# A decoder block's top-k search in whole numbers on two engines, with its last normalisation and its first loads regrouped

## The chip, the cores and the metric

The kernel runs on one core of a Trainium2 chip. The metric is device microseconds of one execution, as the median of several runs. In the text PE is the matmul engine, DVE the vector engine, ACT the scalar engine, POOL GpSimd and SP the engine that issues most DMAs.

## The reference, cut to what matters

One decoder layer over 2 x 1024 tokens of width 256, in three residual blocks, each followed by a layer normalisation: a linear recurrence with a gate, a cross-attention over 64 context rows, and a mixture of 8 experts in which every expert takes its own top 256 of all 2048 tokens.

```python
x = _layernorm(x + _L0_attn_ref(x, ...))
x = _layernorm(x + _L0_xattn_ref(x, ctx_1024, ctx_1024, ...))
x = _layernorm(x + _L0_ffn_ref(x, ...))
...
    k = n_tok // E                                  # 2048 // 8 = 256
    Sm = jax.nn.softmax(xf @ Wr + br, axis=-1)
    G_t, idx_t = jax.lax.top_k(Sm.T, k)             # per expert: its 256 best tokens
    tokens = xf[idx_t.T]
    mid = jax.nn.silu(jnp.einsum('keh,ehf->kef', tokens, W_up[group]) + bu)
    out = jnp.einsum('kef,efh->keh', mid, W_down) + b_down
    y = jnp.zeros_like(xf).at[idx].add(G[..., None] * out)
```

## The kernel before, in words

The program is written by hand, engine by engine, with explicit semaphores. Each engine runs its own list in order; the order of the attention units is a table of lags, and nothing is planned at run time.

**Start.** SP issues the first of four loads of `x` (512 KB each), then three small loads (`ab_s` twice, `PW`, 16 KB each), then the other three loads of `x`. ACT's queue issues `win_s` and `b_in_c`. PE transposes the first block of `x`, then `ab_s` into bank 6, then the second block of `x`, whose first half also goes to bank 6: it waits until DVE has copied `mx_s` out of there (L1470), which DVE does behind its two `XL` copies of the first block.

**Search.** After the router's softmax (`S2`), PE transposes the scores so that a partition holds 128 tokens of one expert (16 partitions to an expert). To find each expert's 256th score, 15 rounds (`ROUNDS`) settle two bits of the score's bit pattern each. In a round DVE counts, for three candidates, how many of the 128 scores reach them (L1736: one instruction and one read of its accumulator per candidate), PE adds the counts over the 16 partitions (L1371, a matmul with three columns), and DVE keeps the best candidate reached (L1746 and L1749), while the four next ones were made ahead (L1741). Then follow the threshold, the slots and the token indices (L1751 to L1804), and POOL's gathers (L788), which wait for the indices.

**Beside the search.** SP loads weights of experts (`WUR`, `WDR`) and stores the rows for scatter and gather. ACT spreads the token numbers (`token_b`, L969) and rounds the first weights to their high part (`up_high`, L987; `down_high`, L977 and L978), each as one piece right after the load; POOL makes the low parts (L764 to L776), and SP loads the next weights into the freed buffers. ACT then loads the table for Silu (L996) and waits for the first expert's tokens.

**Last normalisation.** Once the last scatter has landed, SP loads the summed rows `Y` in eight loads of two tiles. DVE takes statistics of 16 tiles in four groups of four (L1861, L1612), POOL makes the reciprocal deviation of a group (L733, L734), DVE the shift (L1869). ACT normalises three tiles of each group (L886), DVE the fourth (L1872). SP stores two tiles at a time (L646).

## Time and profile before

| | us |
|---|---|
| runs before: median (lowest to highest of 3) | 329.38 (328.53 to 329.5) |
| profiled execution: own time | 328.89 |
| profiled execution: span of the trace | 327.0 |
| last normalisation, from the first statistics to the end | 313.07 to 327.0 |

The busy shares over the span are PE 73%, DVE 57%, ACT 45% and POOL 46%; the chain that ended last is 61% PE, 19% DVE and 7% ACT. The profile lists instructions with start and duration, what an engine's idle time ended on, and the chain of work that ended last. The 1.9 us between the span and the execution's own time lie outside the trace.

### The profile page before, as it was taken

What the parts mean: (1) busy time and instruction counts of PE and PEld (TensorE: products, weight loads), DVE (VectorE), ACT (ScalarE), POOL (GpSimd) and SP (SyncE); (2) the same over time, 40 slices, a digit from 0 to 9 for tenths busy, and PEclk for the clock granted to TensorE, in tenths of its full rate; (3) what the DMA queues carried; (4) which work ended last, traced back from release to release, by engine and by line L of the source; (5) the groups of instructions that cost most, each with busy time, mean ns of one, the idle gap of its engine ahead of it and who ended that gap; (6) DMA issues with size and microseconds to landing.
All of it is one profiled execution on the core that took longest, in us unless ns stands there. A gap on an engine that the chain in (4) does not pass through costs nothing.

```text
span 327.0 us, 4803 instructions
## 1 busy us (share of the span) xinstructions
PE 239.5 (73%) x1543; PEld 190.3 (58%) x1543; DVE 186.7 (57%) x592; ACT 146.6 (45%) x277; POOL 151.6 (46%) x205
## 2 busy tenths in 40 slices
PE   2988997899878889999995310127789999999200
PEld 2754544656444757999993100023789999999100
DVE  2445355667784657856675477782144455864163
ACT  3462310544384735565322361300357887874015
POOL 6396511552525302555222079103779795343333
PEclk9999999999999999999998555555799999999755
DMA  6931031008073653720000499801433836543286
GB/s 195 305 47 34 1 77 23 1 0 185 8 152 91 125 119 68 174 48 2 1 2 1 113 361 414 309 1 33 108 110 99 226 56 137 130 48 35 32 257 257
DMA packets 33691, 35.84 MB, mean 110 GB/s; under 512 B 10371, under 2 KB 25987, under 8 KB 33411
## 3 DMA queue, kind: packets, MB, share of 16 engines
q1 hardware_dynamic: 30242, 31.21, 34.1%
q0 software_dynamic: 3072, 4.26, 7.9%
q8 instruction: 13, 0.21, 0.3%
q10 hardware_dynamic: 352, 0.07, 0.1%
q14 instruction: 12, 0.09, 0.1%
HBM read 18.16 MB, written 8.45 MB: 81 GB/s over the span
## 4 chain that ended last, share of the span: by engine, by line
PE 61%; DVE 19%; ACT 7%; issue 5%; DMA 4%; POOL 3%; SPq 0%; ACTq 0%; DVEq 0%; POOLq 0%
PE bank L1055 13%; PE bank L1285 8%; PE bank L1440 7%; PE bank L1235 4%; DVE junk L1736 4%; PE bank L1272 3%; PE bank L1140 3%; PE bank L1218 2%; PE bank L1204 2%; PE bank L1248 2%; PE bank L1090 2%; ACT bank L1007 2%; PE bank L1149 2%; DMA Y<-summed_rows 1%; POOL rstd L734 1%
## 5 line engine op out<-in xcount | busy, mean ns | idle before, releaser
L733 POOL TENSOR_SCALAR var_eps<-mean_var 128x1 f32<-128x1 f32 (+1 forms) x36 | 8.6, 238 | 89.5 <-DVE mean_var L1612 89.5
L799 POOL DMA_INDIRECT summed_rows<-OUT,idx x16 | 25.6, 1598 | 23.4 <-DMA summed_rows<-OUT,idx 12.3
L1285 PEld LDWEIGHTS bank<-VB,PT 128*128 128x128 f32 x256 | 32.4, 192 | 1.9 <-issue 0.4
L1285 PE MATMUL bank<-VB,PT 128*128 128x34 f32 x256 | 31.2, 268 | 0.0
L1055 PE MATMUL bank<-FTH,WUH 128*128 128x256 f32 x96 | 28.4, 295 | 2.7 <-DVE FTL L1844 2.7
L1055 PE MATMUL bank<-FTL,WUH 128*128 128x256 f32 x96 | 27.5, 286 | 0.0
L1055 PE MATMUL bank<-FTH,WUL 128*128 128x256 f32 x96 | 27.5, 286 | 0.0
L788 POOL DMA_INDIRECT XG<-routed_rows,idx x16 | 15.5, 967 | 23.5 <-DVE idx L1804 18.9
L1619 DVE TENSOR_REDUCE NMF<-bank 128x8 f32<-128x512 f32 x32 | 21.8, 681 | 7.6 <-PE bank L1248 7.5
L1007 ACT ACTIVATE bank<-bank,b_up_c 128x256 f32<-128x256 f32 (+1 forms) x48 | 19.5, 446 | 13.4 <-PE bank L1055 13.4
L1440 PE MATMUL bank<-WDH,MH 128*128 128x256 f32 x80 | 23.1, 288 | 1.3 <-DVE ML L1828 1.3
L734 POOL TENSOR_TENSOR rstd<-var_eps,neg_half 128x1 f32<-128x1 f32 (+1 forms) x36 | 22.4, 623 | 3.0
L1440 PE MATMUL bank<-WDH,ML 128*128 128x256 f32 x80 | 22.6, 282 | 0.0
L1440 PE MATMUL bank<-WDL,MH 128*128 128x256 f32 x80 | 22.6, 282 | 0.0
L1824 DVE TENSOR_TENSOR ML<-bank,MH 128x512 fp32r<-128x512 f32 x16 | 11.0, 689 | 20.2 <-ACT MH L1013 20.1
L900 ACT ACTIVATE PT<-bank 128x512 f32<-128x512 f32 x32 | 18.6, 596 | 8.3 <-PE bank L1272 8.2
L1055 PEld LDWEIGHTS bank<-FTH,WUH 128*128 128x128 f32 x96 | 18.9, 197 | 3.1 <-issue 1.9
L1371 PE MATMUL bank<-cnt,same_expert 128*128 128x3 bf16 x15 | 2.5, 164 | 23.6 <-DVE junk L1736 23.6
L1055 PEld LDWEIGHTS bank<-FTL,WUH 128*128 128x128 f32 x96 | 18.9, 197 | 0.0
L1055 PEld LDWEIGHTS bank<-FTH,WUL 128*128 128x128 f32 x96 | 18.8, 196 | 0.0
L1272 PE MATMUL bank<-QS,KS 128*128 128x512 f32 x32 | 14.9, 466 | 3.8 <-DVE QL L1696 2.2
L1218 PE MATMUL bank<-WOUT,G 128*128 128x256 f32 x64 | 16.3, 382 | 1.7 <-DVE X L1602 1.7
(287 smaller groups left out, 699.3 us busy)
## 6 DMA issues: line engine op xcount, KB each, us to landing
WDR<-in_L_ffn_W_down SPq DMA_DIRECT2D x8, 640.0 KB
QS<-QH SPq DMA_DIRECT2D x32, 128.0 KB, 3.1
WUR<-in_L_ffn_W_up SPq DMA_DIRECT2D x4, 682.0 KB, 5.2
routed_rows<-X SPq DMA_DIRECT2D x2, 1056.0 KB, 10.4
X<-in_x SPq DMA_DIRECT2D x4, 512.0 KB, 5.7
QS<-QL SPq DMA_DIRECT2D x16, 128.0 KB, 3.0
summed_rows<-X SPq DMA_DIRECT2D x2, 1024.0 KB, 9.1
Y<-summed_rows SPq DMA_DIRECT2D x8, 256.0 KB, 4.9
```

Source lines behind the costliest of these rows:

```text
L734: pool.tensor_tensor(rstd[:, at], var_eps[:, at], neg_half[:, 0:width], ALU.pow).then_inc(ln_pool, 1)
L788: pool.indirect_dma_start(XG[:, s, :], None, routed, bass.IndirectOffsetOnAxis(ap=idx[:, s:s + 1].bitcast(U32), axis=0)).then_inc(gathered ...
L799: pool.indirect_dma_start(summed, bass.IndirectOffsetOnAxis(ap=idx[:, 2 * e + h:2 * e + h + 1].bitcast(U32), axis=0), OUT[:, (2 * e + h) % ...
L900: act.activation(PT[m % 2][:, j, :], bank_of(("sc", m, j))[:], ACT.Exp, scale=SCALE)\
L1007: last = act.activation(mid[0:w, i], mid[0:w, i], ACT.Silu, bias=b_up_c[0:w, g, f:f + 1])
L1055: last = pe.matmul(o, a, b, start=(n == 0), stop=(n == 3 * len(pairs) - 1))
L1218: last = pe.matmul(o[:, 0:D], G[:, n, c, s * P:(s + 1) * P], WOUT[:, c, :], start=(c == 0), stop=(c == KC - 1))
L1235: last = pe.matmul(o[:, :], WQ[:, k, c * P:(c + 1) * P], X1[n][:, k], start=(k == 0), stop=(k == KC - 1))
L1272: pe.matmul(o[:, :], KS[:, j, m // 2, :], QS[:, r, j, :], start=True, stop=True)\
L1285: last = pe.matmul(o[:, j * 34:(j + 1) * 34], PT[m % 2][:, j, s * P:(s + 1) * P], VB[:, m // 2, j].rearrange("p h d -> p (h d)"), start=Tr ...
L1440: pe.matmul(o[:, 0:D], a[:, e % 4, f, cols], b[:, e % 3, f], start=(f == 0 and k == 0), stop=False)
L1619: dve.tensor_reduce(NMF[:, t % 2, c * half:(c + 1) * half], bank_of(name)[:].rearrange("p (h k) -> p h k", k=SE), AX.X, ALU.max, negate=Tr ...
```

## The change

**Search.** The scores' bit patterns are split into an upper and a lower half, which become whole numbers in fp32 (`HV`, then `XV`): seven rounds on the upper half, eight on the lower. DVE counts two candidates; the third is counted by ACT as a sum of signs (`ACT.Sign` with a bias per partition and an accumulator output), and a matmul with a constant (`low_count`) turns that sum into a count. `follow` is four sums instead of sixteen ORs. After the totals, DVE counts how many candidates are reached (`over`) and adds that many steps. A copy from PSUM into `junk_f` is put into each round from the third on. ACT's weight pieces and token numbers are cut into twelve parts and issued one in each of rounds 2 to 13 (`beside`), behind that round's count.

**Last normalisation.** Five groups of 4, 4, 4, 2 and 2 tiles; ACT normalises tiles 0 to 11, DVE 12 to 15; nine loads, the first two with one tile each.

**Start.** The four loads of `x` stand in a row on SP; the three small loads go to ACT's queue, around `win_s`.

```diff
+    HIGH_ROUNDS = 7
...
-        y_in = [sem(f"y_in{q}") for q in range(NT // 2)]
+        LAST_GROUPS = ((0, 4), (4, 4), (8, 4), (12, 2), (14, 2))
+        LAST_BY_ACT = 3
+        LOADS = ((0, 1), (1, 1)) + tuple((t, 2) for t in range(2, NT, 2))
+        load_of = [n for n, (_, count) in enumerate(LOADS) for _ in range(count)]
+        y_in = [sem(f"y_in{n}") for n in range(len(LOADS))]
...
                 sp.dma_start(X[:, TPB * n:TPB * (n + 1), 0:D], xr[:, b, j0:j0 + TPB, :]).then_inc(x_in[n], 16)
-                if n == 0:
-                    sp.dma_start(ab_s[0:NS, :], a_mat).then_inc(ab_in, 16)
-                    sp.dma_start(ab_s[NS:P, :], b_mat).then_inc(ab_in, 16)
-                    sp.dma_start(PW[:, 1, :], a_mat).then_inc(ab_in, 16)
...
-            for q in range(NT // 2):
-                sp.dma_start(Y[:, 2 * q:2 * q + 2, :], ys[:, 2 * q:2 * q + 2, :]).then_inc(y_in[q], 16)
+            for n, (t, count) in enumerate(LOADS):
+                sp.dma_start(Y[:, t:t + count, :], ys[:, t:t + count, :]).then_inc(y_in[n], 16)
...
-                sp.wait_ge(ln3_out, 3 * (q // 2) + 2 if q % 2 == 0 else 3 * (q // 2) + 3)
-                if q % 2:
-                    sp.wait_ge(ln3_out_dve, q // 2 + 1)
+                by_act = LAST_GROUPS[LAST_BY_ACT][0]
+                if 2 * q < by_act:
+                    sp.wait_ge(ln3_out, 2 * q + 2)
+                else:
+                    sp.wait_ge(ln3_out_dve, 2 * q + 2 - by_act)
...
-            for q in range(NT // 4):
-                scale(2 * NT + 4 * q, 4, shifted=False)
+            for t, count in LAST_GROUPS:
+                scale(2 * NT + t, count, shifted=False)
...
             with nc.allow_non_contiguous_dma(reason="short bias columns"):
+                act.dma_start(ab_s[0:NS, :], a_mat).then_inc(ab_in, 16)
+                act.dma_start(ab_s[NS:P, :], b_mat).then_inc(ab_in, 16)
                 act.wait_ge(win_zero, 1)
                 act.dma_start(win_s[:, :, NS:P], w_in.rearrange("(c p) n -> p c n", p=P)).then_inc(win_in, 16)
+                act.dma_start(PW[:, 1, :], a_mat).then_inc(ab_in, 16)
                 act.dma_start(b_in_c[NS:P, :], b_in.rearrange("(p a) -> p a", a=1)).then_inc(b_in_in, 16)
...
-
-            act.activation(token_b[:], token_f[:].unsqueeze(2).to_broadcast([P, NT, P]), ACT.Copy).then_inc(step_made, 1)
+            act.activation(warm[:], half_mask[:, 0:1], ACT.Sign)
             act.wait_ge(s2_made, 1)
             act.activation(X[:, :, D:RW], S2[:], ACT.Copy).then_inc(routed_made, 1)
...
+            def down_high(e, part=None):
+                if part in (None, 0):
+                    act.wait_ge(wd_in[e % 2], 80 * (e // 2 + 1))
+                    if e >= 3:
+                        wait_filled(act, ("dn", e - 3, 1))
+                for p, (f, n) in enumerate(((0, 2), (2, 2), (4, 1)) if part is not None else ((0, FC - 1),)):
+                    if part in (None, p):
+                        act.activation(WDH[:, e % 3, f:f + n], WDR[:, e % 2, f:f + n], ACT.Copy)
+                if part in (None, 2):
+                    act.activation(WDH[:, e % 3, FC - 1], WDR[:, e % 2, FC - 1], ACT.Identity,
+                                   bias=stack_one[:, 1:2], scale=stack_sign[:, 1:2]).then_inc(wd_hi, 1)
...
+                    last = act.activation(WUH[:, g % 2, part], WUR[:, g % 2, part], ACT.Copy)
+                    if part == KC - 1:
+                        last.then_inc(wu_hi, 1)
+
+            def tokens_spread(part):
+                at = slice(part * NT // 2, (part + 1) * NT // 2)
+                act.activation(token_b[:, at], token_f[:, at].unsqueeze(2).to_broadcast([P, NT // 2, P]), ACT.Copy)\
+                    .then_inc(step_made, 1)
 
             act.wait_ge(stack_masks, 1)
-            up_high(0)
-            down_high(0)
...
-            up_high(1)
+            act.wait_ge(masks_made, 1)
+            beside = {2: (up_high, 0, 0), 3: (up_high, 0, 1), 4: (tokens_spread, 0), 5: (tokens_spread, 1),
+                      6: (down_high, 0, 0), 7: (down_high, 0, 1), 8: (down_high, 0, 2),
+                      9: (down_high, 1, 0), 10: (down_high, 1, 1), 11: (down_high, 1, 2),
+                      12: (up_high, 1, 0), 13: (up_high, 1, 1)}
+            for r in range(ROUNDS):
+                act.wait_ge(cand_made, r + 1)
+                with nc.allow_low_precision(reason="whole numbers up to 128"):
+                    act.activation(junk_a[:], (HV if r < HIGH_ROUNDS else XV)[:], ACT.Sign, bias=cand[:, r, 2:3],
+                                   accum_out=cnt[:, r, 2:3]).then_inc(cnt_act, 1)
+                if r in beside:
+                    what, *at = beside[r]
+                    what(*at)
             down_high(2)
 
...
-            for t in range(NT):
-                if t % 4 < 3:
-                    normalise(3, t)
+            for t in range(LAST_GROUPS[LAST_BY_ACT][0]):
+                normalise(3, t)
...
                 o = turn(("tot", r))
+                pe.matmul(o[:, 0:3], same_expert[:], low_count[:], start=True, stop=False)
+                pe.wait_ge(cnt_act, r + 1)
                 pe.wait_ge(cnt_made, r + 1)
-                pe.matmul(o[:, 0:3], same_expert[:], cnt[:, r, :], start=True, stop=True)\
+                pe.matmul(o[:, 0:3], same_expert[:], cnt[:, r, :], start=False, stop=True)\
                     .then_inc(sem_filled(("tot", r)), 1)
...
 
 
             wait_filled(dve, "st")
-            dve.tensor_copy(ST[:], bank[0][:, 0:P]).then_inc(moved[0], 1)
-            wait_moved(dve, "st")
+            found = bank[0][:, 0:P].bitcast(I32)
+            link(dve.tensor_scalar(bits[:, 0], found, 16, 16, ALU.logical_shift_right, ALU.logical_shift_left))
             dve.wait_ge(masks_made, 1)
-            dve.tensor_copy(digit_table, steps[:].rearrange("p r j -> p (r j)"))
-            link(dve.tensor_copy(cand[:, 0, :], steps[:, 0, :]))
-            table = digit_table.rearrange("p (r j) -> p r j", j=4)
+            dve.tensor_copy(step_table, steps[:])
+            dve.tensor_copy(cand[:, 0], first[:, 0])
+            dve.tensor_copy(cand[:, HIGH_ROUNDS], first[:, 1])
+            dve.tensor_copy(HV[:], bits[:, 0]).then_inc(cand_made, 1)
             for r in range(ROUNDS):
-                for j in range(3):
-                    last = dve.tensor_scalar(junk[:, j, :], ST[:], cand[:, r, j:j + 1].bitcast(F32), 0.0, ALU.is_ge,
+                dve.wait_ge(cand_made, r + 1)
+                values = HV if r < HIGH_ROUNDS else XV
+                for j in range(2):
+                    last = dve.tensor_scalar(junk[:, j, :], values[:], cand[:, r, j:j + 1], 0.0, ALU.is_ge,
                                              ALU.add, accum_out=cnt[:, r, j:j + 1])
                 last.then_inc(cnt_made, 1)
 
-                nxt = table[:, r + 1, :] if r + 1 < ROUNDS else table[:, 0, 3:4].to_broadcast([P, 4])
-                link(dve.tensor_tensor(follow[:, r], cand[:, r, :].unsqueeze(2).to_broadcast([P, 4, 4]),
-                                       nxt.unsqueeze(1).to_broadcast([P, 4, 4]), ALU.bitwise_or))
+                link(dve.tensor_tensor(follow[:, r], cand[:, r, :], step_table[:, r, 4:8], ALU.add))
+                if r == 0:
+                    dve.tensor_scalar(bits[:, 1], found, 0xFFFF, None, ALU.bitwise_and).then_inc(moved[0], 1)
+                if r == 1:
+                    wait_moved(dve, "st")
+                    dve.tensor_copy(LV[:], bits[:, 1]).then_inc(rest_made, 1)
+                if r == HIGH_ROUNDS:
+                    dve.tensor_copy(high_part, high_end[:, 3:4])
+                if r > 1:
+                    dve.tensor_copy(junk_f[:], bank[7][:, 256:328].unsqueeze(1).to_broadcast([P, 2, 72]))
                 name = ("tot", r)
                 wait_filled(dve, name)
-                held = follow[:, r, 0:3, :].bitcast(F32)
-                dve.scalar_tensor_tensor(held, bank_of(name)[:, 0:3].unsqueeze(2).to_broadcast([P, 3, 4]),
-                                         TOP - 0.5, held, ALU.is_ge, ALU.mult).then_inc(sem_moved(name), 1)
+                dve.tensor_scalar(junk_n[:], bank_of(name)[:, 0:3], TOP - 0.5, 0.0, ALU.is_ge, ALU.add,
+                                  accum_out=over[:, r:r + 1]).then_inc(sem_moved(name), 1)
                 wait_moved(dve, name)
-                link(dve.tensor_reduce(cand[:, r + 1, :].bitcast(F32),
-                                       follow[:, r].bitcast(F32).rearrange("p v j -> p j v"), AX.X, ALU.max))
-            dve.tensor_scalar(rt[:], ident[:, 0:E], cand[:, ROUNDS, 3:4].bitcast(F32), None, ALU.mult)\
+                reached = (high_end if r + 1 == HIGH_ROUNDS else low_end)[:] if r + 1 in (HIGH_ROUNDS, ROUNDS) else \
+                    cand[:, r + 1, :]
+                last = dve.scalar_tensor_tensor(reached, step_table[:, r, 0:4], over[:, r:r + 1], follow[:, r],
+                                                ALU.mult, ALU.add)
+                if r + 1 == HIGH_ROUNDS:
+                    link(last)
+                    dve.wait_ge(rest_made, 1)
+                    last = dve.scalar_tensor_tensor(XV[:], HV[:], high_end[:, 3:4], LV[:], ALU.subtract, ALU.add)
+                last.then_inc(cand_made, 1)
+            dve.wait_ge(cand_made, ROUNDS + 1)
+            link(dve.tensor_tensor(thr_i[:], high_part, low_end[:, 3:4], ALU.bitwise_or))
+            dve.tensor_scalar(rt[:], ident[:, 0:E], thr_i[:].bitcast(F32), None, ALU.mult)\
...
-                if b == 0:
-                    dve.wait_ge(step_made, 1)
+                dve.wait_ge(step_made, b + 1)
...
+            def last_statistics(group):
+                t0, count = LAST_GROUPS[group]
+                for t in range(t0, t0 + count):
+                    dve.wait_ge(y_in[load_of[t]], 16)
                     dve.bn_stats(bn6[:, 2 * NT + t, :], Y[:, t, :]).then_inc(ln_stats, 1)
-                    if t % 4:
+                    if t > t0:
                         mean_variance(3, t - 1)
...
-                if 4 * q < NT:
-                    mean_variance(3, 4 * q + 3)
-                if q:
...
+                mean_variance(3, t0 + count - 1)
+
+            def last_shift(group):
+                t0, count = LAST_GROUPS[group]
+                at = slice(2 * NT + t0, 2 * NT + t0 + count)
+                dve.wait_ge(ln_pool, 2 * NT + group + 1)
+                dve.scalar_tensor_tensor(shift[:, at].unsqueeze(2), mean_var[:, at, 0:1], -1.0,
+                                         rstd[:, at].unsqueeze(2), ALU.mult, ALU.mult).then_inc(ln3_shift, 1)
+
+            def last_normalise(group):
+                t0, count = LAST_GROUPS[group]
+                dve.wait_ge(ln_pool, 2 * NT + group + 1)
+                for t in range(t0, t0 + count):
+                    k = 2 * NT + t
+                    dve.tensor_scalar(Y[:, t, :], Y[:, t, :], mean_var[:, k, 0:1], rstd[:, k:k + 1],
+                                      ALU.subtract, ALU.mult).then_inc(ln3_out_dve, 1)
+
+            for group in range(len(LAST_GROUPS) + 1):
+                if group < len(LAST_GROUPS):
+                    last_statistics(group)
+                if 1 <= group <= LAST_BY_ACT:
+                    last_shift(group - 1)
+                if group > LAST_BY_ACT:
+                    last_normalise(group - 1)
```

## Rows read from the trace of the kernel before

**Rows 1.** The chain that ended last, search: start us, us, what.
```profile
185.55 0.30 DVE ST L1728
185.87 0.22 DVE bank L1731
186.20 0.90 DVE junk L1736 x6
...
187.24 0.18 PE bank L1371
187.52 0.18 DVE follow L1746
187.72 0.19 DVE cand L1749
...
210.40 0.90 DVE junk L1736 x6
```

**Rows 2.** Groups by line and shape, 183 to 212 us: busy us, mean ns, idle before.
```profile
L1736 DVE TENSOR_SCALAR_CACHE_REDUCE junk<-ST,cand 128x128 bf16<-128x128 f32 x45 | 13.2, 343 | 0.5
L1736 DVE DVE_READ_ACCUMULATOR junk<-ST,cand 128x1 bf16 x45 | 3.8, 85 | 0.0
L977 ACT ACTIVATE WDH<-WDR 128x1280 fp32r<-128x1280 f32 x3 | 3.8, 1270 | 14.2 <-DMA WDR<-in_L_ffn_b_down 14.2
L987 ACT ACTIVATE WUH<-WUR 128x1536 fp32r<-128x1536 f32 x2 | 3.0, 1483 | 2.2 <-issue 2.1
L1746 DVE SCALAR_TENSOR_TENSOR follow<-bank,follow 128x12 f32<-128x12 f32 x15 | 2.6, 171 | 5.1 <-PE bank L1371 5.1
L978 ACT ACTIVATE WDH<-WDR,stack_one,stack_sign 128x256 fp32r<-128x256 f32 x3 | 1.8, 585 | 0.0
```

**Rows 3.** Groups by line and shape, DVE, whole span: without and with a per-partition scalar.
```profile
L1827 DVE TENSOR_TENSOR ML<-bank,MH 128x256 fp32r<-128x256 f32 x8 | 3.4, 422 | 6.3 <-ACT MH L1016 6.3
L1828 DVE SCALAR_TENSOR_TENSOR ML<-bank,stack_low,MH 128x256 fp32r<-128x256 f32 x8 | 3.8, 474 | 0.0
```

**Rows 4.** ACT's instructions in order of time, 183 to 232 us.
```profile
183.74 0.31 ACT L967 ACTIVATE ex<-lm 128x128 f32<-128x128 f32 x1 [1.50 <-DVE lm L1717]
...
210.77 1.28 ACT L996 ACT_TABLE_LOAD   x1
212.06 0.20 ACT L996 ACTIVATE warm<-half_mask 128x1 f32<-128x1 f32 x1
229.99 0.60 ACT L1025 ACTIVATE FTH<-bank 128x512 fp32r<-128x512 f32 x1 [17.72 <-PE bank L1408]
```

**Rows 5.** POOL's instructions in order of time, 190 to 232 us.
```profile
202.56 3.42 POOL L764 TENSOR_TENSOR WUL<-WUR,WUH 128x1536 fp32r<-128x1536 f32 x1
224.87 1.26 POOL L788 DMA_INDIRECT XG<-routed_rows,idx  x1 [18.89 <-DVE idx L1804]
```

**Rows 6.** DVE's, ACT's, POOL's and SP's instructions in order of time, last normalisation.
```profile
315.89 0.43 DVE L1861 BATCH_NORM_STATS2 bn<-Y 128x6 f32<-128x256 f32 x1 [0.29 <-DMA Y<-summed_rows]
317.01 1.58 ACT L886 ACTIVATE Y<-Y,shift,rstd 128x256 f32<-128x256 f32 x3 [15.68 <-DVE shift L1869]
321.08 3.31 ACT L886 ACTIVATE Y<-Y,shift,rstd 128x256 f32<-128x256 f32 x6 [0.45 <-DVE shift L1869]
321.54 1.04 POOL L734 TENSOR_TENSOR rstd<-var_eps,neg_half 128x4 f32<-128x4 f32 x1
323.92 0.82 SPq L646 DMA_DIRECT2D out<-Y  x2
```

**Rows 7.** Two stretches: us, busy by engine, clock, DMA share, GB/s.
```profile
311.50:317.70 6.20, 0.00 (x0) 0.00 (x0) 4.34 (x20) 0.69 (x2) 1.81 (x4) 0.50 0.96 311
...
325.00:326.00 1.00, 0.00 (x0) 0.00 (x0) 0.00 (x0) 0.00 (x0) 0.00 (x0) 0.50 1.06 410
```

**Rows 8.** PE's and ACT's instructions in order of time, start.
```profile
8.58 1.94 PE L1090 MATMUL bank<-ident,X 128*128 128x128 f32 x8 [1.48 <-DVE mx_s L1470]
6.07 0.60 ACT L823 ACTIVATE XH<-bank 128x512 fp32r<-128x512 f32 x1 [0.47 <-PE bank L1090]
```

**Rows 9.** DMA queues from 0 to 4.5 us: packets, MB, share of 16 engines.
```profile
q10 hardware_dynamic: 255, 0.05, 5.7%
```

72 lines of the change are left out of this document (38 added, 34 removed).

## The prediction

> **What bounds the kernel now.** First the table of stretches and the chain that ended last. Two of the three edits lie on that chain where no other engine covers them. In the search the chain goes round from DVE's counts to PE's sum and back: the first counts start at 186.20 and the fifteenth at 210.40 [rows 1], so a round takes 24.20 / 14 = 1.729 us. The reader sees its links there: 0.90 for three counts, 0.14 until PE starts (187.24), 0.28 until DVE starts on the totals (187.52), 0.42 for `follow` and `cand` until the next count. Then the groups of the same stretch, for what one instruction costs: a count is 343 ns and its accumulator read 85 ns [rows 2], and as the three end 0.90 after the first began, one more count adds (0.90 - 0.085) / 3 = 0.27. Then the lists of ACT and POOL: ACT waits 17.72 us for the first expert's tokens and POOL 18.89 us for the indices [rows 4, 5], so their own work beside the search has time left. Last the end: DVE waits 0.29 us for its fourth load at 315.89, and from there DVE, POOL, ACT and SP work in a row to the last two stores [rows 6], under DMA engines that are 96% busy from 311.5 to 317.7 [rows 7]. At the start PE's second block is held by DVE's `mx_s`, not by `x` [rows 8].
>
> **The rounds.** DVE loses one of three counts: -0.27. Whether that shows depends on ACT, whose count runs at the same time. ACT starts 0.04 after DVE lets it go (the step from `cand`'s end, 187.90, to DVE's own next count). Its 128 columns cost: a plain pass is (1483 - 1270) / 256 = 0.83 ns a column plus 0.20 us; `L978` with two per-partition operands takes 585 ns for 256 columns, where a plain pass would take 417, so one operand is 0.084 [rows 2]. Together 0.20 + 0.11 + 0.084 = 0.39. The accumulator's read on ACT has no row: between nothing and a whole smallest instruction, 0.20 [rows 4]. So ACT's count is there 0.43 to 0.63 after the round's start, DVE's two at 0.90 - 0.27 = 0.63. I take DVE as the last, so nothing is lost to ACT.
>
> After PE, DVE has two instructions as before, but others. `over` counts over three columns in PSUM: nearest is L1746 with 171 ns, whose tail overlaps the read by 343 - 270 = 70, plus the read of 85: 0.19 [rows 2]. The new candidate is a scalar_tensor_tensor of four columns with a per-partition scalar: 0.17 plus 0.05, the difference of L1828 and L1827 [rows 3]: 0.22. With the steps of 0.03 and 0.04 between them that is 0.48 against 0.42: +0.06. Bounds: as cheap as the two they replace (0), or with no overlap and a scalar at ACT's 0.084 (0.256 + 0.255 + 0.07 = 0.58: +0.16). I take 0.06, as each part has a near row. A round thus falls by 0.21 (0.11 to 0.27), fifteen by 3.15 (1.65 to 4.05).
>
> `junk_f` runs while PE adds: `follow` ends near 0.72, 144 columns from PSUM cost a little over `ST`'s 0.30 for 128 [rows 1], so DVE is free near 1.03, and the totals come at 0.63 + 0.14 + 0.28 = 1.05. The copy costs nothing; if it were 0.1 longer, it would cost 0.1 in 13 rounds, 1.1 in all. The constant's matmul runs ahead of the wait and is covered by it.
>
> **What the search gets on top, once.** Before the rounds: from `ST`'s start to the first count there are 0.65 us now [rows 1]; the shift takes the place of `ST`, the table doubles to 120 columns (0.22 for 60, 0.30 for 128: +0.07), a second short copy and `HV` with 128 columns (at most 0.30) come in: +0.45 (0.3 to 0.5). Between rounds 7 and 8 `XV`, 128 columns with a scalar, stands on the path: 0.30 + 0.05 + 0.03 = +0.38. After the last round the OR of the halves: 0.17 + 0.03 = +0.20. Sum +1.03 (0.8 to 1.2). The search together: -3.15 + 1.03 = **-2.1** (-3.2 to -0.5).
>
> **ACT's pieces and who waits for them.** A piece stands behind ACT's count, 0.43 to 0.63 into a round of 1.52, and the next count is due at 1.56. Halves of the up weights cost 0.20 + 768 x 0.83 = 0.84, halves of the token numbers 1.06, the largest down part 0.42 + 0.585 less overlap: all fit but the token halves, which may be 0.1 late in two rounds; counted as 0. Queued behind them on ACT are only the next counts, and on those PE waits. What is late next: the last high part ends in round 13, at 186.65 + 13 x 1.52 + 0.6 + 0.84 = 207.9; POOL's low part of it takes 3.42 [rows 5] and may have one more of that size queued ahead, so POOL, which ends at 205.98 now, ends by 214.8. Its next work is the gather, 2 us earlier than 224.87, so 8 us are left. SP's next weight loads wait for those low parts and start as much later; ACT's rounding behind them has the 17.72 us before `FTH` [rows 4]. Without that cover the delay would go on the path whole.
>
> One new table: Sign is asked for behind `ex`. If it needs a load, the row of a load is 1.28 us, and the instruction behind it starts with it (210.77 + 1.28 = 212.05, next at 212.06) [rows 4]. From `ex`'s end, 184.05, that gives 185.33, plus 0.20 for the warm-up and 0.30 for the copy of `S2`: 185.8, before the first candidates at about 186.65. So it costs nothing.
> The Trainium skill, "ScalarE: Activation LUTs", What ACT_TABLE_LOAD costs, charges a switch about 2.66 us, as a drain of 1.38 comes with the load. By it the first count of ACT would be ready near 187.2 instead of 186.65 and the sum would be about 0.5 smaller; the rows above show no drain.
>
> **The last normalisation.** ACT does 12 tiles in a row instead of 9 with waits between. Three take 1.58 from 317.01, so with 0.50 for each further one [rows 6] twelve end at 317.01 + 1.58 + 9 x 0.50 = 323.1, where nine end now at 321.08 + 3.31 = 324.39. DVE's four tiles are ready by then: POOL's last power ends at 322.58 now with four tiles, and two tiles after it at no more than 0.5 each make 323.6. But the stores bunch: the one of tiles 10 and 11 leaves at 323.1, the next two at most 0.41 apart (two take 0.82 [rows 6]), the last at 323.9 instead of 324.4. At 410 GB/s [rows 7] 262 KB take 0.64. From the first issue to the end of the data that is a latency L and three transfers, 323.1 + L + 1.92, where now it is two, 323.92 + L + 1.28: 325.02 + L against 325.20 + L. So 0.5 us of earlier issue is worth -0.2. Against it stands the load: with two single tiles ahead, the load that DVE waits for at 315.89 is one issue later in the queue; under busy DMA engines that is between 0 and one issue's 0.41. I take 0.2. The last stage: **0.0** (-0.3 to +0.4). The move of three normalisations off DVE is hidden by ACT, which becomes the bound here.
>
> **The start.** With all of `x` in a row the second block lands earlier, but PE starts on it at 8.58 because `mx_s` frees bank 6 then [rows 8]: 0. The small loads now run beside the first block on ACT's queue. There 255 small packets took 5.7% of 16 engines over 4.5 us [rows 9], 16 ns each; 128 more are 128 x 16 / 16 = 0.13 us in front of the first block, at worst, and ACT's three more issues eat its 0.47 us of idle before `XH` [rows 8]. **+0.1** (0 to 0.4). Later loads on SP start up to 1.9 us earlier; nothing on the chain waits for them.
> The Trainium skill, "Trainium Kernel Development and Optimization", Key Constraints, says that DMAs from all queues run on the same 16 engines and interleave, so that a second issuer saves issue time only. It speaks against any gain here, as the rows do; the sum by it is the same +0.1 or worse.
>
> **Sum.** -2.1 + 0.0 + 0.1 = -2.0 on the profiled execution's 328.89: 326.9. That execution lies 0.5 under the median of the runs, 329.38, which gives 327.4. I forecast 327.2, -0.6%. What a measurement of this kernel can tell from no change is about 0.3%, 1.0 us.
>
> **Rivals.**
> 1. *ACT's count is the last of the round* (the other side). PE waits for both counts. Rounds cost as much as now when ACT's count comes 0.63 + 0.21 = 0.84 after the round's start; with the +1.1 of the other terms spread over 15 rounds the kernel gets slower from 0.77 on, which is an accumulator read of 0.34, or pieces that overrun by as much. For it: no row of such a read; against it: the smallest instruction on ACT is 0.20. At 0.90 the rounds gain -0.21 + 0.27 = +0.06 each: 0.9 + 1.1 = +2.0, 331.2. Chance 0.10.
> 2. *The fixed parts eat the saving.* DVE's `over` and its scalar operand cost their upper ends, or `junk_f` ends 0.1 late: -1.65 + 1.2 + 0.1, about -0.4, to -1.0: 328.4 to 329. For it: small DVE instructions are nearly all fixed cost here (171 ns for 12 columns). Chance 0.22.
> 3. *The tail of a round is no longer than now*: -4.05 + 0.8, about -3.2 with the rest 0: 326. For it: the replaced instructions were as small. Chance 0.20.
> 4. *The search does not end earlier for the experts*, because low parts or loads moved behind it are late: up to +2. Against it are the 8 us above. Chance 0.03.
>
> My forecast has 0.45. Faster by over 0.3%: 0.45 + 0.20 and a little of rival 2: 0.68. Within 0.3%: 0.21. Slower: 0.11. The range 325.5 to 329.2 takes in rivals 2 and 3 and leaves out rivals 1 and 4 and the ends; the likeliest case alone spans 326.4 to 328.2.
>
> **What would show it.** Rounds 1.52 us apart, with PE's matmul released by DVE's count, not ACT's; ACT's read under 0.2; first count near 186.65; POOL idle over 8 us before the first gather; ACT's last normalisation near 323.1 and three stores behind each other; PE's second block still at about 8.6. Wrong if PE is released by ACT, if rounds with a piece are longer than those without, if DVE starts late on the totals behind `junk_f`, or if the first block of `x` lands more than 0.4 later.

## The result, and the profile after

The change made the kernel slower. The comparable runs of the two kernels stand at a ratio of 1.0137 (95% interval 1.0102 to 1.0171), which is 4.5 us on 329.3; the two profiled executions are 328.89 and 332.12 us, 3.2 apart. The prediction had 327.2 and a range up to 329.2: wrong, on the other side. Executions over 1.5% slower than the fastest of the same kernel, in which TensorE's mean granted clock was lower too, are left out of all ratios.

The chain of each profiled execution, cut at points that both have, gives the account of the 3.3 us between the two spans (327.0 and 330.3):

| stretch | before | after | difference | predicted |
|---|---|---|---|---|
| start to PE's second block | 8.58 | 11.04 | +2.46 | +0.1 |
| to the first read of the scores | 176.97 | 178.43 | +1.46 | 0 |
| scores to indices | 38.84 | 38.56 | -0.28 | -2.1 |
| indices to the first load of `Y` | 85.55 | 84.11 | -1.44 | 0 |
| first load of `Y` to the end of the span | 17.06 | 18.16 | +1.10 | 0.0 |

**The start.** The chain of waits of the kernel after, in its first 11 us (start, duration, what):

```profile
1.95 6.51 DMA win_s<-in_L_attn_W_in
8.46 0.02 issue
8.48 0.42 ACT WINH L842
8.90 0.49 ACT XH L848
9.39 0.02 issue
9.42 1.29 DVE XL L1514 x2
10.71 0.20 DVE mx_s L1519
```

And the timeline of the same stretch (start, duration, engine, line, operation, and in brackets the idle time before it with what ended it):

```profile
0.72 2.12 SPq L544 DMA_DIRECT2D X<-in_x  x4
...
1.95 0.60 ACTq L836 DMA_DIRECT2D win_s<-in_L_attn_W_in  x1
...
5.36 1.94 PE L1137 MATMUL bank<-ident,X 128*128 128x128 f32 x8 [5.36 <-DMA X<-in_x]
...
8.48 0.42 ACT L842 ACTIVATE WINH<-win_s 128x256 fp32r<-128x256 f32 x1 [3.24 <-DMA win_s<-in_L_attn_W_in]
...
8.71 0.42 PE L1144 MATMUL bank<-ident,ab_s 128*64 128x128 f32 x1 [1.41 <-DMA PW<-in_L_attn_A]
```

The answer to [rows 8]: PE's second block is still held by `mx_s`, but `mx_s` now comes 2.46 us later, because `win_s` lands 6.51 us after its issue, and not 3.50. Behind `WINH` in ACT's order stand the two `XH`, behind them DVE's `XL`, behind those `mx_s`.

**The search.** The last round and the threshold, from the timeline of DVE, ACT, PE and POOL:

```profile
210.20 0.17 PE L1420 MATMUL bank<-cnt,same_expert 128*128 128x3 bf16 x1 [1.24 <-DVE junk L1788]
...
210.40 0.16 DVE L1804 TENSOR_SCALAR_CACHE_REDUCE junk_n<-bank 128x3 bf16<-128x3 f32 x1
...
210.60 0.22 DVE L1809 SCALAR_TENSOR_TENSOR cand<-bank,over,follow 128x4 f32<-128x4 f32 x1
...
210.86 0.40 ACT L1037 ACTIVATE junk_a<-XV,cand 128x128 bf16<-128x128 f32 x1 [0.21 <-DVE cand L1809]
211.17 0.19 ACT L1037 ACTIVATION_READ_ACCUMULATOR junk_a<-XV,cand 128x1 bf16 x1
211.40 0.09 DVE L1788 DVE_READ_ACCUMULATOR junk<-XV,cand 128x1 bf16 x1
...
212.49 3.50 DVE L1818 TENSOR_SCALAR rt<-ident,thr_i 128x8 f32<-128x8 f32 x1
212.54 3.42 POOL L786 TENSOR_TENSOR WUL<-WUR,WUH 128x1536 fp32r<-128x1536 f32 x1
...
216.05 0.60 PE L1424 MATMUL bank<-rt,ones_f 128*128 128x8 f32 x2 [4.25 <-DVE rt L1818]
...
217.38 0.22 DVE L1828 TENSOR_TENSOR eq<-ge,gt 128x128 bf16<-128x128 bf16 x1
```

The same instruction before, from DVE's timeline:

```profile
212.12 0.23 DVE L1751 TENSOR_SCALAR rt<-ident,cand 128x8 f32<-128x8 f32 x1
```

Set against [rows 1, 2]: PE is released by DVE's count, as forecast; ACT's is there 0.50 after the round's start. From the first read of the scores to the start of `rt` it takes 23.02 us instead of 26.57: the search itself gained 3.55, more than forecast. Then `rt`, the threshold spread over eight columns, takes 3.50 us where it took 0.23, and ends 0.03 after POOL's low part of the up weights. That leaves 0.28 of the gain. No view lists a wait here: the time is booked as busy time of DVE. A tiny instruction with a duration of this size is where a reader must look for a wait.

**The rest.** In stretches of equal length (busy us of PE, its weight loads, DVE, ACT and POOL, then the granted clock, the DMA engines' share and GB/s), first before, then after:

```profile
113.10:116.50 3.40, 3.40 (x22) 2.67 (x21) 2.18 (x6) 1.41 (x3) 2.09 (x1) 1.00 0.98 220
231.70:235.10 3.40, 3.40 (x16) 3.40 (x17) 0.00 (x0) 0.58 (x2) 2.58 (x3) 0.50 0.46 122
```

```profile
113.10:116.50 3.40, 3.40 (x18) 3.32 (x17) 1.58 (x5) 1.57 (x4) 0.10 (x1) 0.55 1.00 198
231.70:235.10 3.40, 2.08 (x9) 0.94 (x7) 0.58 (x1) 0.60 (x1) 2.49 (x4) 0.82 0.48 119
```

Where no such stretch falls into the first expert (after, runs 3, 4, 10, 11 and the new end of 7), that row of the table is 83.98 to 84.28; where one does (before, runs 1, 2, 8, 9 and the old end of 7), 85.48 to 85.74; run 5 (84.85) and run 6 (85.26), in which POOL's work was moved there, lie between. Of the +1.46 the stretch is 0.8 to 1.2: with the new start and without it (runs 2, 4 and 10) the row is 177.25 to 177.63. What is left of it is no more than executions differ by, 176.58 to 177.59 with the old start.

**The end.** From the timeline of the last stage, the answer to [rows 6]:

```profile
318.25 0.43 DVE L1928 BATCH_NORM_STATS2 bn<-Y 128x6 f32<-128x256 f32 x1
...
320.61 0.75 DVE L1928 BATCH_NORM_STATS2 bn<-Y 128x6 f32<-128x256 f32 x2 [1.29 <-DMA Y<-summed_rows]
...
322.45 4.04 ACT L911 ACTIVATE Y<-Y,shift,rstd 128x256 f32<-128x256 f32 x8 [1.01 <-DVE shift L1937]
...
322.84 1.04 POOL L756 TENSOR_TENSOR rstd<-var_eps,neg_half 128x4 f32<-128x4 f32 x1
...
324.28 0.72 POOL L756 TENSOR_TENSOR rstd<-var_eps,neg_half 128x2 f32<-128x2 f32 x1
...
325.57 0.77 POOL L756 TENSOR_TENSOR rstd<-var_eps,neg_half 128x2 f32<-128x2 f32 x1
326.38 0.73 DVE L1945 TENSOR_SCALAR Y<-Y,mean_var,rstd 128x256 f32<-128x256 f32 x2 [0.61 <-POOL rstd L756]
```

DVE waits 1.29 us for the load of tiles 8 and 9, and from there POOL's three powers stand one behind the other on the path.

### The profile page after: what moved, and what is told of

It is laid out like the page before. It is cut to its first block, busy times and chain, and to the rows that moved or that the text cites. A ratio compares the mean times of both kernels' runs of the same rounds, so it can differ in the third digit from the quotient of the medians.

```text
span 330.3 us, 4879 instructions
## 1 busy us (share of the span) xinstructions
PE 239.7 (73%) x1558; PEld 190.6 (58%) x1558; DVE 191.6 (58%) x596; ACT 154.1 (47%) x315; POOL 156.2 (47%) x221
## 3 DMA queue, kind: packets, MB, share of 16 engines
HBM read 18.16 MB, written 8.45 MB: 81 GB/s over the span
## 4 chain that ended last, share of the span: by engine, by line
PE 58%; DVE 20%; ACT 7%; DMA 5%; issue 4%; POOL 3%; SPq 1%; ACTq 0%; DVEq 0%; POOLq 0%
PE bank L1102 12%; PE bank L1332 8%; PE bank L1489 7%; PE bank L1282 4%; DVE junk L1788 3%; PE bank L1319 3%; PE bank L1187 3%; PE bank L1265 2%; PE bank L1251 2%; DMA win_s<-in_L_attn_W_in 2%; ACT bank L1055 2%; PE bank L1295 2%; DMA Y<-summed_rows 2%; POOL rstd L756 2%; PE bank L1275 2%
## 5 line engine op out<-in xcount | busy, mean ns | idle before, releaser
L755 POOL TENSOR_SCALAR var_eps<-mean_var 128x1 f32<-128x1 f32 (+2 forms) x37 | 8.8, 237 | 90.6 <-DVE mean_var L1661 90.4
L821 POOL DMA_INDIRECT summed_rows<-OUT,idx x16 | 28.1, 1758 | 19.4 <-DMA summed_rows<-OUT,idx 8.8
L1102 PE MATMUL bank<-FTH,WUH 128*128 128x256 f32 x96 | 27.6, 287 | 2.7 <-DVE FTL L1910 2.7
L1102 PE MATMUL bank<-FTL,WUH 128*128 128x256 f32 x96 | 26.8, 279 | 0.0
L1102 PE MATMUL bank<-FTH,WUL 128*128 128x256 f32 x96 | 26.8, 279 | 0.0
L756 POOL TENSOR_TENSOR rstd<-var_eps,neg_half 128x1 f32<-128x1 f32 (+2 forms) x37 | 22.9, 619 | 3.1
L1102 PEld LDWEIGHTS bank<-FTH,WUH 128*128 128x128 f32 x96 | 18.1, 188 | 3.1 <-issue 1.9
L1102 PEld LDWEIGHTS bank<-FTL,WUH 128*128 128x128 f32 x96 | 18.2, 190 | 0.0
L1102 PEld LDWEIGHTS bank<-FTH,WUL 128*128 128x128 f32 x96 | 18.0, 188 | 0.0
```

Source lines behind the costliest of these rows:

```text
L756: pool.tensor_tensor(rstd[:, at], var_eps[:, at], neg_half[:, 0:width], ALU.pow).then_inc(ln_pool, 1)
L821: pool.indirect_dma_start(summed, bass.IndirectOffsetOnAxis(ap=idx[:, 2 * e + h:2 * e + h + 1].bitcast(U32), axis=0), OUT[:, (2 * e + h) % ...
L1102: last = pe.matmul(o, a, b, start=(n == 0), stop=(n == 3 * len(pairs) - 1))
```

## The experiments

My theory after the two traces: three separate losses (start 2.5, `rt` 3.3, end 1.1) hide a search that gained 3.55. The rivals: a loss is taken up further down; `rt` is long for a reason of its own; the end's loss belongs to that one execution. Twelve kernels were run:

| kernel | ratio to before (95%) | PE's second block | scores to indices | first load of `Y` to end |
|---|---|---|---|---|
| before | 1 | 8.58 | 38.84 | 17.06 |
| after | 1.0137 (1.0102 to 1.0171) | 11.04 | 38.56 | 18.16 |
| start undone | 0.9989 (0.9939 to 1.0039) | 8.56 | 38.59 | 17.49 |
| `rt` from PSUM | 1.0043 (0.9990 to 1.0097) | 11.76 | 37.08 | 17.74 |
| low part later | 1.0054 (0.9997 to 1.0111) | 11.53 | 35.31 | 18.05 |
| end undone | 1.0102 (0.9965 to 1.0239) | 11.17 | 38.57 | 18.13 |
| start alone | 1.0107 (1.0074 to 1.0141) | 11.37 | 38.85 | 17.22 |
| `win_s` first | one run | 11.10 | 38.59 | 18.00 |
| best, old end | 0.9909 (0.9869 to 0.9949) | 8.52 | 35.31 | 17.86 |
| best, new end | 0.9944 (0.9903 to 0.9986) | 8.85 | 35.30 | 17.70 |
| `x` held back | one run | 9.34 | 38.56 | 18.18 |
| no filler | one run | 11.20 | 39.06 | 17.62 |
| best, pairs | 0.9903 (0.9852 to 0.9954) | 8.61 | 35.30 | 17.21 |
| both from SBUF | one run | 8.52 | 37.94 | 17.61 |

**1. The start undone.**

```diff
                 sp.dma_start(X[...], xr[...]).then_inc(x_in[n], 16)
+                if n == 0:
+                    sp.dma_start(ab_s[0:NS, :], a_mat).then_inc(ab_in, 16)
...
-                act.dma_start(ab_s[0:NS, :], a_mat).then_inc(ab_in, 16)
...
```

> The changed kernel with the loads of the start as before: three small loads on SP behind the first block of x. Theory: the new start costs 2.46 us at PE's second block (8.58 to 11.04), because win_s lands 6.5 us after its issue and not 3.5, and nothing later takes this up; so win_s lands near 5.2 again, PE's second block starts near 8.6 and the kernel is 2.2 to 2.5 us shorter than the changed kernel, near 1.006 of the kernel before. Rival: the loss at the start is taken up by a later wait (the block units have spare time); then the scores are transposed at the same time as in the changed kernel and the end moves by less than 0.5 us.

PE's second block is back at 8.56, the scores at 185.14, and the kernel is level with the one before. The late start is not taken up later. The gain is more than the expected 2.2 to 2.5: the scores come 4.33 earlier than in the kernel after, 1.85 of it behind the second block, where the stretch at the lower level is missing too.

**2. The start alone**, put into the kernel before.

```diff
-                if n == 0:
-                    sp.dma_start(ab_s[0:NS, :], a_mat).then_inc(ab_in, 16)
...
+                act.dma_start(ab_s[0:NS, :], a_mat).then_inc(ab_in, 16)
...
```

> The kernel before with nothing changed but its start: four loads of x in a row on SP, the three small loads on ACT's queue around win_s. Theory: the start alone costs 2.3 to 2.7 us at PE's second block (8.58 becomes about 11), it is still there when the scores are transposed (185.5 becomes 187.9 to 189.4, the larger one if the granted clock falls for 3.4 us near 113 as in three of the four profiles with this start) and at the end: about 1.008 of the kernel before. Rival: the price shows only together with the other edits, since POOL makes more constants at the start of the changed kernel; then the second block starts within 0.5 us of before.

Seen from the other side it costs 2.79 at the second block, 3.45 at the scores and 1.07% of the time. The only stretch at the lower level between these two points is the one that the kernel before has as well, the last 8.4 us ahead of the scores, and the 0.66 that come on top there are no more than executions differ by. Of the kernel's loss of 1.37% the start alone accounts for most.

**3. `win_s` first on ACT's queue**, in the kernel after.

```diff
+                act.wait_ge(win_zero, 1)
+                act.dma_start(win_s[:, :, NS:P], ...).then_inc(win_in, 16)
                 act.dma_start(ab_s[0:NS, :], a_mat).then_inc(ab_in, 16)
...
```

> The changed kernel with win_s issued first on ACT's queue, the three small loads behind it. Two theories of why win_s lands 6.5 us after its issue. One: it stands behind the two ab_s loads on its own queue; then it lands 3.5 us after its issue, near 5.2, and PE's second block is back near 8.6 unless ab_s, now later, holds it. The other: the four loads of x, 2 MB issued in 2.8 us without a gap, stand ahead of it on the shared DMA engines, where before three slow small issues on SP left a gap; then it still takes 5.5 us or more and lands after 7.2, whatever its place on ACT's queue.

Neither theory's number was hit: 5.2 by the one, 7.2 or later by the other, and 6.79 measured. From the timeline:

```profile
1.66 0.49 ACTq L834 DMA_DIRECT2D win_s<-in_L_attn_W_in  x1
...
6.82 0.42 ACT L842 ACTIVATE WINH<-win_s 128x256 fp32r<-128x256 f32 x1 [0.69 <-DMA win_s<-in_L_attn_W_in]
...
10.20 0.42 PE L1144 MATMUL bank<-ident,ab_s 128*64 128x128 f32 x1 [3.04 <-DMA PW<-in_L_attn_A]
```

`win_s` takes 5.1 us, and now the load behind it, `PW`, is the late one. A load reports its landing in sixteen parts, the landing marks. The last mark of each load in the three executions shows the pattern (issued, landed, in us; the issue of the later blocks of `x` is taken from the four issues' 2.1 us):

| load | before | after | `win_s` first |
|---|---|---|---|
| `x` block 1 | 0.72, 4.81 | 0.72, 5.22 | 0.72, 5.09 |
| `x` block 2 | 3.12, 8.44 | about 1.2, 6.72 | about 1.2, 6.59 |
| `win_s` | 1.66, 5.16 | 1.95, 8.46 | 1.66, 6.79 |
| `x` block 3 | about 3.8, 9.88 | about 1.8, 8.66 | about 1.8, 8.44 |
| `PW` | 2.49, 6.03 | 2.58, 8.67 | 3.46, 10.16 |
| `x` block 4 | about 4.3, 11.39 | about 2.3, 10.25 | about 2.3, 10.28 |

`win_s` lands with the block of `x` that was issued last ahead of it, though that is on the other queue: the third block after, the second here, the first before. `PW` of the kernel after is less late than that: it is issued 0.3 behind the fourth block and lands with the third. Before, SP's three small issues of 0.6 us each kept the second block of `x` back until 3.12, and all four small loads slipped in front of it.

**4. The later blocks of `x` held back** until `win_s` is there.

```diff
+                if n == 1:
+                    sp.wait_ge(win_in, 16)
                 sp.dma_start(X[...], xr[...]).then_inc(x_in[n], 16)
```

> The changed kernel with SP holding the second load of x (and all behind it) until win_s has landed. Theory: the DMA engines serve the loads about in the order of their issue, whichever queue they come from, and a small load lands with the load of x that was issued ahead of it; with one load of x ahead all four small loads land by 5.6 us, mx_s is copied near 8.2, and PE's second block then hangs on the second load of x alone, issued near 5.0 and landing 3.2 to 3.8 us later, so near 8.5: a start as good as before, if the last two loads of x are not late in their turn. Rival: the small loads are slow because ACT's queue is slow; then win_s and PW land after 7.5 again and PE's second block is past 10.5.

```profile
5.24 0.42 ACT L844 ACTIVATE WINH<-win_s 128x256 fp32r<-128x256 f32 x1 [0.18 <-DMA win_s<-in_L_attn_W_in]
...
6.58 0.42 PE L1146 MATMUL bank<-ident,ab_s 128*64 128x128 f32 x1
9.34 1.97 PE L1139 MATMUL bank<-ident,X 128*128 128x128 f32 x8 [2.33 <-DMA X<-in_x]
```

With the same issues on ACT's queue `win_s` takes 3.25 us and `PW` 2.78, so ACT's queue is not slow by itself; the loads were late behind the blocks of `x`. The second block of `x` then lands at 9.29, 0.8 later than I expected, so this is no better than the start of before.

**5. `rt` from PSUM.**

```diff
+            dve.tensor_copy(ident_table, ident[:, 0:E])       # eight columns of bank 7
...
-            dve.tensor_scalar(rt[:], ident[:, 0:E], thr_i[:].bitcast(F32), None, ALU.mult)\
+            dve.tensor_scalar(rt[:], ident_table, thr_i[:].bitcast(F32), None, ALU.mult)\
```

> The changed kernel with the eight columns of ident that the threshold instruction reads copied to PSUM ahead of the rounds, so that this instruction reads PSUM in place of SBUF. Theory: the 3.50 us of it is a wait for POOL's low part of the up weights (212.54 to 215.96), and only instructions of DVE that read and write SBUF alone wait so; the instruction takes about 0.25 again. Two outcomes: the indices come 3.2 us earlier, or the wait moves on to the next SBUF-only instruction of DVE (eq, or the first scan) and 1 to 2.5 us of it stay. Rival: the instruction is long for a reason of its own operands (the semaphore, the bit pattern taken as fp32); then it stays at 3.5 us wherever it reads from.

DVE's timeline, and POOL's last low part:

```profile
213.34 0.23 DVE L1820 TENSOR_SCALAR rt<-bank,thr_i 128x8 f32<-128x8 f32 x1
213.37 3.42 POOL L787 TENSOR_TENSOR WUL<-WUR,WUH 128x1536 fp32r<-128x1536 f32 x1
...
214.96 1.92 DVE L1830 TENSOR_TENSOR eq<-ge,gt 128x128 bf16<-128x128 bf16 x1
```

`rt` is back at 0.23, and the wait has moved on to `eq`, which reads two tiles of SBUF: 1.92 in place of 0.22, to 0.09 after POOL's end. `gt` and `ge` between them, which read one operand from PSUM, take 0.39 and 0.38 beside POOL. So the time is not `rt`'s own, and not every instruction of DVE waits. Not even every one that reads and writes SBUF alone does: the rounds' counts are of that kind, and in the kernel after they kept their 0.34 beside POOL's first low part:

```profile
196.05 3.42 POOL L786 TENSOR_TENSOR WUL<-WUR,WUH 128x1536 fp32r<-128x1536 f32 x1 [8.85 <-ACT WUH L1019]
196.11 0.34 DVE L1788 TENSOR_SCALAR_CACHE_REDUCE junk<-HV,cand 128x128 bf16<-128x128 f32 x1
```

**6. POOL's low part later**, behind the first four gathers.

```diff
             down_low(1)
-            up_low(1)
             wait_moved(pool, "idx")
...
             for s in range(NT):
+                if s == 4:
+                    up_low(1)
                 pool.indirect_dma_start(
```

> The changed kernel with POOL's second low part of the up weights moved behind its first four gathers; ACT's pieces stay. Theory: POOL is then idle while DVE makes the threshold, rt takes 0.23 us, and the indices come 3.3 us earlier than in the changed kernel (3.6 us after the kernel before becomes about 0.3); the kernel is about 3 us shorter than the changed one, 1.005 of the kernel before. Rival: DVE's 3.50 us has nothing to do with POOL; then rt stays at 3.5 us with POOL idle. Third: the moved low part holds up the gathers of the third expert or later, or DVE in the experts' stage; then the indices gain 3.3 and the end less.

With POOL idle `rt` takes 0.23, and scores to indices 35.31, 3.25 less than in the kernel after. About 1 us is lost again behind the indices (85.26 to the first load of `Y`, where it took 84.11, with no further stretch at the lower level in either); the gathers behind the fourth and POOL's next low part come 3.5 us later there, but that this is the cause was not tried.

**7. Two versions that put this together**: the new search, the start of before, ACT's pieces packed into rounds 2 to 11 (token numbers last) so that POOL is done ahead of `rt`, and the lower half of the scores in PSUM; once with the old end and once with the new.

```diff
+        low_part = bank[6][:, 0:P]
...
-            beside = {2: (up_high, 0, 0), 3: (up_high, 0, 1), 4: (tokens_spread, 0), ...
+            beside = {2: (up_high, 0, 0), 3: (up_high, 0, 1), 4: (down_high, 0, 0), 5: (down_high, 0, 1),
+                      6: (down_high, 1, 0), 7: (down_high, 1, 1), 8: (up_high, 1, 0), 9: (up_high, 1, 1),
+                      10: (tokens_spread, 0), 11: (tokens_spread, 1)}
...
-                    last = dve.scalar_tensor_tensor(XV[:], HV[:], high_end[:, 3:4], LV[:], ALU.subtract, ALU.add)
+                    last = dve.scalar_tensor_tensor(XV[:], HV[:], high_end[:, 3:4], low_part, ALU.subtract, ALU.add)
```

> The search of the change with the start and the last normalisation of before; ACT's pieces packed into rounds 2 to 11 with the token numbers last, and the lower half of the scores in PSUM. Theory: POOL is done with its low parts near 207.6 in the clock of the kernel before, ahead of rt; the instruction with two operands that joins the halves reads only one of them from SBUF and does not wait for POOL although POOL is then at work; so from the scores to the indices it takes 35.3 us where the kernel before takes 38.8, and the kernel is 3.3 us shorter than the one before: 0.990. Rival: the packed pieces make ACT's count the last of the rounds they stand in (a piece of 1.1 us in 0.9 us of room), which costs 0.1 to 0.3 in up to six rounds, so that 1 us or more of the gain is lost; or SP's earlier weight loads disturb the first gathers.

> As the run with the last normalisation of before, but with that of the change. Theory: the two last stages cost the same within what the loads scatter by. The new one reaches tile 8 about 2 us earlier and is then held by that tile's load, which has landed 7.8 to 8.5 us after the first issue so far, and needs 9.75 us from there: 17.5 to 18.2 from the first issue to the end. The one of before needs 16.9 plus its wait for a late load: 17.1 and 18.1 so far. So this kernel is 0 to 0.5 us slower than the other one. Rival: the new grouping is slower by itself by 1.1 us, 0.3% of the time.

The one with the old end, DVE and POOL:

```profile
196.11 2.88 POOL L793 TENSOR_TENSOR WDL<-WDR,WDH 128x1280 fp32r<-128x1280 f32 x1
196.15 0.35 DVE L1809 SCALAR_TENSOR_TENSOR XV<-HV,high_end,bank 128x128 f32<-128x128 f32 x1
...
204.09 3.41 POOL L784 TENSOR_TENSOR WUL<-WUR,WUH 128x1536 fp32r<-128x1536 f32 x1
...
208.22 0.23 DVE L1813 TENSOR_SCALAR rt<-ident,thr_i 128x8 f32<-128x8 f32 x1
```

POOL is done at 207.50, 0.7 ahead of `rt`; `XV`, with one operand in PSUM, runs beside POOL in 0.35; the rounds stay at 1.43, so the packed pieces cost nothing; 35.3 and a ratio of 0.990 were expected. Both kernels are faster than the one before, by 0.9% and 0.6%; their intervals overlap, and which end is better is not told by them.

**8. Both operands from SBUF**, the reverse of that last line.

```diff
-                    last = dve.scalar_tensor_tensor(XV[:], HV[:], high_end[:, 3:4], low_part, ALU.subtract, ALU.add)
+                    last = dve.scalar_tensor_tensor(XV[:], HV[:], high_end[:, 3:4], LV[:], ALU.subtract, ALU.add)
```

> As the kernel with the new search (pieces packed), the old start and the old end, but with the lower half of the scores in SBUF as in the change, so that the instruction which joins the halves (XV) reads both operands from SBUF while POOL is at its low part of the down weights. Theory: a DVE instruction that reads two operands from SBUF waits for the whole of POOL's running instruction; XV, 0.35 us with one operand in PSUM, takes until POOL's instruction is done, about 2.5 to 2.9 us more, and the indices come that much later. Rival: only the instructions seen so far (a plain multiplication by a scalar, a subtraction of bf16 tiles) wait and this three-operand form does not; then XV takes 0.39 us as in the change.

```profile
208.09 2.88 POOL L793 TENSOR_TENSOR WDL<-WDR,WDH 128x1280 fp32r<-128x1280 f32 x1
208.13 2.98 DVE L1809 SCALAR_TENSOR_TENSOR XV<-HV,high_end,LV 128x128 f32<-128x128 f32 x1
```

2.98 us, to 0.14 after POOL's end, and scores to indices 2.63 longer: it waits. (In this execution and in that of run 11 TensorE was granted its lower level for some 25 us from about 110 on, in that of run 6 for some 10 us between 114 and 131. That is ahead of the stages that are compared here.)

**9. No filler.**

```diff
-                if r > 1:
-                    dve.tensor_copy(junk_f[:], bank[7][:, 256:328].unsqueeze(1).to_broadcast([P, 2, 72]))
```

> The changed kernel without the copy into junk_f, which computes nothing. Theory: the copy keeps DVE busy until PE's totals are there, and a DVE that is kept busy takes up the totals 0.20 us after PE's start, where one that stands waiting takes 0.28 us (as in the kernel before); so each of the 13 rounds gets 0.08 longer, 1.43 becomes 1.51, about 1.0 us from the first count to the threshold. Rival: the copy is only in the way or without effect; then the rounds stay at 1.43 or get shorter.

```profile
198.23 0.16 PE L1420 MATMUL bank<-cnt,same_expert 128*128 128x3 bf16 x1 [1.32 <-DVE junk L1788]
...
198.51 0.16 DVE L1802 TENSOR_SCALAR_CACHE_REDUCE junk_n<-bank 128x3 bf16<-128x3 f32 x1 [0.37 <-PE bank L1420]
```

DVE starts on the totals 0.28 after PE, with 0.37 of idle time before it; with the filler it is 0.20 (210.20 to 210.40 above). Rounds are 1.52 without it and 1.43 with it, and first to fifteenth count takes 21.41 instead of 20.48: the copy is worth 0.93. `rt` starts 0.46 behind POOL's low part there and takes 2.99, again to 0.03 after POOL's end.

**10. The end undone**, in the kernel after.

```diff
-            for t, count in LAST_GROUPS:
-                scale(2 * NT + t, count, shifted=False)
+            for q in range(NT // 4):
+                scale(2 * NT + 4 * q, 4, shifted=False)
...
```

> The changed kernel with the last normalisation as before (four groups of four, eight loads of two tiles, DVE one tile in four). Theory: the new grouping costs 1.1 us from the landing of the last scatter to the end (18.24 against 17.14), so the kernel is about 1.1 us shorter than the changed one, 1.010 of the kernel before. Rival: the 1.1 us is the scatter's or the clock's and not the groups'; then landing to end stays at 18.2.

The rival is borne out: 18.13 with the old end as well. Over the executions, the old end took 17.06 to 18.13 (mean of five 17.6), the new one 17.49 to 18.18 (mean of eight 17.9); with such a spread the 0.3 between the means is not shown to be the grouping's. By the landing marks, in each of them one load has a part that lands 1.3 to 3 us after its first part (mostly 0.4 to 1 in the loads ahead of it), and all loads behind it are late with it; with the old end DVE then waited at tile 4 or 6, with the new one at tile 8.

**11. Five groups with loads in pairs**, on the kernel with the new end of 7.

```diff
-        LOADS = ((0, 1), (1, 1)) + tuple((t, 2) for t in range(2, NT, 2))
+        LOADS = tuple((t, 2) for t in range(0, NT, 2))
```

> The kernel with the new search (pieces packed) and the old start, with the five groups of the last normalisation but eight loads of two tiles. Theory: in the six executions with the two single-tile loads the load of tiles 8 and 9 landed 7.8 to 8.5 us after the first issue, in the four with eight loads 6.7 to 7.6, and with the five groups 9.72 us follow from there to the end; so the load lands near 7.2 and the stage takes 16.9 to 17.3 us in place of 17.5 to 18.2: 0.3 to 0.9 us less than with nine loads, ratio to the kernel before near 0.989. Rival: the first statistics start 0.75 us later with pairs, and that is passed on to the end; then the stage stays at 17.5 or more.

```profile
317.57 0.75 DVE L1928 BATCH_NORM_STATS2 bn<-Y 128x6 f32<-128x256 f32 x2 [8.54 <-DMA Y<-summed_rows]
...
320.33 0.43 DVE L1928 BATCH_NORM_STATS2 bn<-Y 128x6 f32<-128x256 f32 x1 [0.29 <-DMA Y<-summed_rows]
...
321.94 0.75 DVE L1928 BATCH_NORM_STATS2 bn<-Y 128x6 f32<-128x256 f32 x2 [0.52 <-DMA Y<-summed_rows]
```

The first load is issued at 314.39, so tile 8's statistics start 7.55 after it, and 17.21 after it the kernel ends, 9.66 later, as with nine loads. The first statistics start 0.8 later, and nothing depends on that. The stage is 0.3 to 1.0 shorter than in the eight executions with nine loads, but no shorter than the old end at its best (17.06 before, 17.22 in run 2), and this is one execution; the ratio, 0.9903, cannot tell it from the other two.

## Why the prediction was wrong

Two steps failed. "So 8 us are left" took POOL's later low parts to be free, and they cost 3.27 of the 3.55 that the search gained. "The start: +0.1" took the small loads to run beside the first block of `x`, and the new start cost 2.46 at PE's second block. The other terms, one by one:

- **Rounds**, 1.52 predicted: 1.43. ACT's count (0.43 to 0.63 predicted, 0.50 measured) and its read (under 0.20 predicted, 0.19 measured) came out, PE hangs on DVE's count, and no table load stands behind `ex`. The mis-sized term is "the copy costs nothing": I asked only whether `junk_f` could be late. It makes DVE's start on the totals 0.08 earlier, and without it the round is the 1.52 of my sum. So that the search gained more than forecast was not foreseen.
- **Fixed parts**, +1.03 predicted. First read to first count 0.91 (predicted 1.10), `XV` +0.39 (predicted +0.38), OR and `rt`'s start as predicted within 0.1. With the rounds the search gained 3.55, where -2.1 and at most -3.2 was forecast.
- **"So 8 us are left"**, the step that failed in the search. POOL's low parts ended at 215.96, 1.2 later than my bound on a chain that starts 3.9 later, and POOL was idle for 12.55 us before the gather; SP's loads behind them started 10 us later (208.20 against 198.23) and were hidden as forecast, since `FTH` came 5.79 after the indices, before 5.60. That was the wrong consumer. I costed who waits for the low parts and not who runs beside them: before, POOL was done at 205.98 [rows 5], 6 us ahead of `rt`, and the pieces moved its last low part onto `rt`. Price 3.27, shown by runs 5 to 8. I had rival 4 (low parts moved behind the search are late) at 0.03 and up to +2; the mechanism is another, but the place is the same.
- The Trainium skill, "SBUF — State Buffer", Who interferes with whom, states this: VectorE and GpSimd share one pair of SBUF ports, and the first to come holds it for its whole instruction. VectorE can need it for a plain `tensor_scalar` or copy between SBUF tiles, not for the form that also writes out its accumulator, and it needs it for two SBUF inputs beside a GpSimd instruction that reads SBUF. The traces agree: `rt` 3.50, `eq` 1.92 and `XV` 2.98 ended 0.03 to 0.14 us after POOL's instruction, `rt` and `XV` with an operand in PSUM took 0.23 and 0.35 beside it, and the counts, which write out their accumulator, took 0.34. Which came first is not to be read from the rows: `rt`'s starts 0.05 ahead of POOL's, and it waited all the same. It was to be had before the prediction, and the question to put to the trace was which of DVE's instructions would now fall under POOL's.
- **The start**, +0.1 (0 to 0.4) predicted: +2.46. I priced the small packets in front of the first block of `x` (5.22 after against 4.81: 0.4, my upper end) and wrote that the small loads "now run beside the first block". What stood in front of what was the other way round: the blocks of `x`, issued 1.9 us earlier, stand in front of `win_s` and `PW`. My row for `mx_s` told that the second block hangs on it; I did not follow `mx_s` back to `win_s`, whose `WINH` stands ahead of `XH` on ACT; there were 0.47 us to spare [rows 8].
- The Trainium skill, "Trainium Kernel Development and Optimization", Key Constraints, which I weighed, says that a second issuing queue only saves issue time, since all queues share the same engines. The sum by it was "the same +0.1 or worse"; it was worse. Of the interleaving the rows show little: `win_s` landed with the third block of `x`, issued 0.2 us ahead of it, while `PW` overtook the fourth block.
- **The last normalisation**, 0.0 (-0.3 to +0.4) predicted: +1.10 in this pair of executions, +0.3 between the means of all, which is inside the range. "One issue later" was sized 0.2; tile 8's load lands 0.8 later on the mean with nine loads (7.8 to 8.5 us after the first issue) than with eight (6.7 to 7.6). And a power of two tiles takes 0.72 to 0.77 on POOL, and not 0.5, with 0.23 to 0.37 for `var_eps` in front, so that POOL's three stand on the path, which my sum of ACT's twelve tiles did not hold.

What stays open: in which order the DMA engines serve two queues, as `PW` does not follow the order of issue; why one part of a load comes late in every execution of the last stage; and what puts a stretch of 3.4 us at the lower clock into the attention units. It was seen there with the new start in five of eight profiles (after, runs 3, 5, 6 and 9) and with the old one in none of four (before, run 1 and the two of 7), while the other two with the old start (runs 8 and 11) have the 25 us from about 110 on. It was not tried by itself.
